# Other slots for the steps of a fused four-layer kernel, and the probability product ahead of the transpose on TensorE

## The edit

It alters entries of the three slot tables, so the order of instructions on the engines, and swaps two calls on TensorE: the product with V (`times_v`, head n - 3) is issued ahead of the transposes of the probabilities (`turn_p`, head n - 2). No instruction is added or taken away, and no tile, buffer or semaphore changes.

```diff
@@ -67,36 +67,36 @@
 
 LAG_T, LAG_V = 2, 3
 SLOTS = HEADS
-AT = {"x4": (30, 40), "ctx_spread": (17, 39), "ctx": (20, 36), "ctx_scale": (20, 36), "wo": (21, 37), "x5": (21, 38),
-      "inv5": (30, 40), "hn": (22, 39), "hn_turn": (24, 40), "hT": (23, 40), "x5b": (31, 51),
+AT = {"x4": (21, 43), "ctx_spread": (16, 41), "ctx": (20, 36), "ctx_scale": (20, 36), "wo": (21, 37), "x5": (21, 38),
+      "inv5": (21, 43), "hn": (22, 39), "hn_turn": (24, 40), "hT": (23, 40), "x5b": (38, 49),
       "w1": ((25, 26, 28, 29), (41, 42, 43, 45)), "h1": ((25, 26, 28, 29), (41, 42, 43, 45)),
-      "ff": ((26, 28, 29, 30), (42, 43, 45, 46)), "w2": ((31, 33, 33, 34), (47, 48, 49, 51)), "out": (35, 51),
-      "store": (51, 51), "prods_p": (1, 14), "prods": (1, 13), "diffs": (2, 15), "edges": (3, 15), "l0": (4, 17),
-      "x1": (5, 18), "relu": (5, 18), "x1_turn": (6, 20), "x1T": (6, 20), "res1": (7, 29), "down": (8, 21),
-      "hid": (8, 21), "expert": (9, 22), "expT": (8, 21), "up": (9, 23), "xs": (9, 23), "inv0": (11, 31),
-      "x2": (10, 24), "stat0": (10, 25), "avg0": (11, 26), "var0": (11, 27), "inv1": (13, 32), "x2_turn": (12, 28),
-      "aff0": (12, 28), "x2b": (13, 35), "y0": (12, 28), "w_in": (13, 29), "z": (14, 31), "avg1": (16, 32),
-      "var1": (16, 32), "inv2": (16, 38), "aff1": (17, 33), "y1": (17, 33), "w_out": (19, 35), "x3": (19, 36),
-      "inv3": (27, 39), "xn3": (20, 37), "x3_turn": (21, 37), "x4T": (22, 37), "q": (24, 39), "qf": (23, 39),
+      "ff": ((26, 27, 29, 30), (42, 43, 45, 46)), "w2": ((31, 33, 33, 34), (47, 48, 49, 51)), "out": (35, 51),
+      "store": (46, 52), "prods_p": (1, 14), "prods": (1, 13), "diffs": (2, 15), "edges": (3, 15), "l0": (4, 17),
+      "x1": (5, 18), "relu": (5, 18), "x1_turn": (6, 20), "x1T": (6, 19), "res1": (12, 17), "down": (8, 21),
+      "hid": (8, 21), "expert": (9, 22), "expT": (8, 21), "up": (9, 23), "xs": (9, 23), "inv0": (13, 25),
+      "x2": (10, 24), "stat0": (10, 25), "avg0": (11, 27), "var0": (11, 28), "inv1": (13, 30), "x2_turn": (12, 28),
+      "aff0": (12, 28), "x2b": (13, 27), "y0": (12, 28), "w_in": (13, 29), "z": (14, 31), "avg1": (16, 32),
+      "var1": (16, 32), "inv2": (15, 38), "aff1": (17, 33), "y1": (17, 33), "w_out": (19, 35), "x3": (19, 36),
+      "inv3": (18, 41), "xn3": (20, 37), "x3_turn": (23, 37), "x4T": (22, 37), "q": (24, 39), "qf": (23, 39),
       "q_split": (25, 40), "q_out": (25, 42), "k": (25, 40), "kf": (25, 40), "k_split": (26, 41), "k_out": (26, 41),
-      "v": (28, 45), "V": (29, 46), "mask": (20, 2)}
-AT_FIRST = {"s_trig": (1, 1), "s_onehot": (2, 2), "s_grid": (1, 1), "s_h1": (2, 2), "s_h2": (4, 4), "s_h2t": (5, 5),
-            "s_sel": (2, 2), "s_cond": (8, 8), "s_condt": (10, 10), "s_mask": (18, 18), "s_rows": (15, 15),
-            "x4": (32, 43), "s_fill": (1, 1), "s_bq": (16, 16), "s_w2": (34, 34), "prods_p": (0, 11),
-            "prods": (2, 4), "diffs": (2, 12), "edges": (2, 13), "l0": (2, 18), "x1": (3, 17), "relu": (3, 14),
-            "x1_turn": (3, 20), "x1T": (6, 15), "res1": (0, 21), "down": (4, 20), "hid": (6, 15), "expert": (5, 20),
-            "expT": (7, 15), "up": (6, 21), "xs": (5, 19), "inv0": (1, 24), "x2": (8, 20), "stat0": (8, 21),
-            "avg0": (13, 24), "var0": (9, 28), "inv1": (8, 28), "x2_turn": (14, 28), "aff0": (10, 29),
-            "x2b": (4, 25), "y0": (7, 31), "w_in": (15, 29), "z": (12, 31), "avg1": (15, 33), "var1": (13, 32),
-            "inv2": (11, 35), "aff1": (13, 33), "y1": (7, 33), "w_out": (18, 35), "x3": (17, 36), "inv3": (15, 39),
-            "xn3": (17, 37), "x3_turn": (20, 37), "x4T": (20, 37), "q": (21, 38), "qf": (20, 38),
-            "q_split": (26, 40), "q_out": (21, 42), "k": (23, 40), "kf": (20, 40), "k_split": (26, 41),
-            "k_out": (29, 42), "v": (28, 45), "V": (30, 45)}
-AT_LAST = {"ctx_spread": (19, 39), "ctx": (20, 42), "ctx_scale": (20, 35), "wo": (21, 42), "x5": (21, 40),
-           "inv5": (30, 48), "hn": (23, 42), "hn_turn": (24, 46), "hT": (23, 38), "x5b": (46, 55),
-           "w1": ((25, 27, 28, 29), (48, 50, 50, 57)), "h1": ((25, 26, 28, 29), (39, 49, 53, 54)),
-           "ff": ((26, 28, 29, 30), (43, 56, 56, 58)), "w2": ((31, 38, 42, 45), (59, 59, 61, 63)), "out": (62, 66),
-           "store": (77, 78)}
+      "v": (28, 45), "V": (29, 47), "mask": (20, 2)}
+AT_FIRST = {"s_trig": (1, 1), "s_onehot": (2, 2), "s_grid": (1, 1), "s_h1": (1, 1), "s_h2": (5, 5), "s_h2t": (6, 6),
+            "s_sel": (2, 2), "s_cond": (10, 10), "s_condt": (11, 11), "s_mask": (23, 23), "s_rows": (16, 16),
+            "x4": (30, 44), "s_fill": (0, 0), "s_bq": (17, 17), "s_w2": (24, 24), "prods_p": (0, 12),
+            "prods": (1, 11), "diffs": (1, 13), "edges": (3, 14), "l0": (2, 18), "x1": (3, 21), "relu": (5, 16),
+            "x1_turn": (4, 19), "x1T": (6, 16), "res1": (0, 18), "down": (4, 21), "hid": (6, 16), "expert": (5, 21),
+            "expT": (6, 16), "up": (7, 23), "xs": (6, 24), "inv0": (3, 23), "x2": (6, 24), "stat0": (6, 27),
+            "avg0": (10, 24), "var0": (10, 29), "inv1": (9, 27), "x2_turn": (13, 24), "aff0": (10, 29),
+            "x2b": (4, 28), "y0": (8, 25), "w_in": (14, 29), "z": (14, 29), "avg1": (17, 31), "var1": (18, 30),
+            "inv2": (13, 37), "aff1": (20, 33), "y1": (10, 33), "w_out": (18, 35), "x3": (22, 36), "inv3": (14, 37),
+            "xn3": (22, 37), "x3_turn": (22, 37), "x4T": (18, 37), "q": (23, 38), "qf": (19, 38),
+            "q_split": (25, 40), "q_out": (24, 41), "k": (23, 40), "kf": (24, 40), "k_split": (26, 41),
+            "k_out": (24, 41), "v": (24, 45), "V": (29, 45)}
+AT_LAST = {"ctx_spread": (15, 40), "ctx": (20, 36), "ctx_scale": (20, 38), "wo": (21, 36), "x5": (21, 39),
+           "inv5": (25, 43), "hn": (23, 40), "hn_turn": (24, 50), "hT": (23, 41), "x5b": (38, 70),
+           "w1": ((25, 26, 28, 29), (50, 52, 52, 55)), "h1": ((25, 26, 27, 29), (42, 47, 49, 49)),
+           "ff": ((26, 28, 28, 30), (43, 49, 58, 58)), "w2": ((31, 34, 44, 46), (60, 60, 61, 61)), "out": (79, 88),
+           "store": (78, 89)}
 SP_AT = {"front": (0, 7), "stacks": (1, 2, 9, 11), "mask": 6, "rows": (12, 3)}
 END = 2 * SLOTS
 STEPS = FB // 2
@@ -1379,8 +1379,8 @@
                     pe.wait_ge(stack_loaded[n // GROUP], (j + 1) * 16 * 2 * len(STACK_RUNS))
                 if n < HEADS:
                     scores(j, n)
+                times_v(lagged(j, n, LAG_V, with_back))
                 turn_p(lagged(j, n, LAG_T, with_back))
-                times_v(lagged(j, n, LAG_V, with_back))
 
             for s in (pv_mm, pt_tr, wo_mm):
                 pe.sem_inc(s, LEAD)
```

## The computation

```python
x = relu(x + dt * (0.5 * second_derivatives(B * x) - gradient(A * x)))          # layer 0
h = gelu(x @ down_W.T + down_b)                                                 # layer 1: adapter,
h = h @ expert_W[id].T + expert_b[id] + domain_emb[id]                          # one expert per sequence
x = layernorm_rows(h @ up_W.T + up_b + x) * gamma + beta
scale, shift = film(t)                                                          # layer 2
y = silu(scale * (layernorm_whole(x) * gamma2 + beta2) + shift) @ W_in + b_in
x = silu(scale * (layernorm_whole(y) * gamma2 + beta2) + shift) @ W_out + b_out + x
x = layernorm_rows(x) * (1 + ada_scale) + ada_shift                             # layer 3: attention,
q, k, v = x @ Wq + bq, x @ Wk + bk, x @ Wv + bv                                 # 16 heads of 16
p = softmax(where(mask, -inf, q @ k.T / 4 + attention_bias))                    # per head, 256x256
x = x + (p @ v) @ Wo + bo
h = layernorm_rows(x) * g2 + b2
x = x + gelu2(h @ W1 + b1) @ W2 + b_2                                           # 256 -> 1024 -> 256
```

## The kernel as it stood

| what | value |
|---|---|
| median of 3 runs | 981.03 us (980.82 to 981.24) |
| the profiled execution: its own time, its span | 981.03 us, 979.2 us |
| busy: PE, DVE, ACT, POOL | 89%, 78%, 75%, 24% |
| chain that ended last, by engine | PE 58%, DVE 19%, ACT 12%, issue 8%, DMA 2%, POOL 2% |
| PE busy in 50.00:75.00, in 75.00:100.00 | 18.63 us, 13.61 us |
| PE busy in each 110 us stretch from 180 to 840 | 102.72 to 102.78 us |
| PE busy in 930.00:955.00, in 955.00:980.00 | 20.82 us, 19.45 us |

### Profiler output for the unedited kernel

One profiled execution on the slowest core, in us unless ns is written; L12 is line 12 of the kernel. 1 busy time (PEld: TensorE's weight loads), 2 busy tenths in 40 slices (PEclk: granted clock), 3 DMA queues, 4 the chain that ended last, 5 costly groups with the idle time before them and its releaser, 6 DMA issues.

```text
span 979.2 us, 18085 instructions
## 1 busy us (share of the span) xinstructions
PE 875.9 (89%) x5643; PEld 665.9 (68%) x5731; DVE 766.4 (78%) x2375; ACT 730.5 (75%) x1901; POOL 237.9 (24%) x237
## 2 busy tenths in 40 slices
PE   8675878998999989998999989998999989999988
PEld 6353546776777766776777766776777767776766
DVE  7466787798797888798897888888897888867532
ACT  3133867978789787978789787978789787978672
POOL 1233123122232224122232223212232223111000
PEclk8677898999999999999999999999999999999999
DMA  9814553644436254643446253644546253544600
GB/s 251 232 46 123 152 162 98 173 132 113 140 124 178 82 161 119 167 131 115 143 124 178 82 161 120 161 127 117 145 130 179 81 159 121 145 135 138 171 7 22
DMA packets 133081, 130.88 MB, mean 134 GB/s; under 512 B 18265, under 2 KB 123481, under 8 KB 132969
## 3 DMA queue, kind: packets, MB, share of 16 engines
q1 hardware_dynamic: 101072, 111.49, 40.3%
q10 hardware_dynamic: 31914, 18.23, 6.6%
HBM read 112.61 MB, written 17.07 MB: 132 GB/s over the span
## 4 chain that ended last, share of the span: by engine, by line
PE 58%; DVE 19%; ACT 12%; issue 8%; DMA 2%; POOL 2%; SPq 0%; DVEq 0%; ACTq 0%; POOLq 0%
PE ff_ps L1319 11%; PE G L1115 7%; PE PT_ps L1345 7%; PE ctx_ps L1366 5%; PE scores_ps L1331 5%; DVE bias L904 4%; PE ff_ps L1300 4%; PE G L1200 3%; ACT Pr L1041 3%; PE G L1123 2%; PE scores_ps L1328 2%; PE ff_ps L1286 2%; ACT front L990 2%; PE G L1196 2%; ACT PT L1054 1%
## 5 line engine op out<-in xcount | busy, mean ns | idle before, releaser
L1041 ACT ACTIVATE Pr<-bias,nmax 128x256 f32<-128x256 f32 x512 | 256.2, 505 | 131.5 <-DVE nmax L904 130.6
L904 DVE CUSTOM_DVE_ANT_0 bias<-scores_ps,bias 128x256 f32<-128x256 f32 x512 | 196.2, 420 | 90.4 <-issue 44.2
L1345 PE MATMUL PT_ps<-ident,Pr 128*128 128x128 f32 x1024 | 155.9, 274 | 10.4 <-ACT PT L1054 10.4
L1054 ACT ACTIVATE PT<-PT_ps 128x512 f32<-128x512 f32 x256 | 148.9, 582 | 0.4 <-PE PT_ps L1345 0.4
L544 POOL TENSOR_TENSOR rstd<-var,half_neg 128x2 f32<-128x2 f32 (+1 forms) x64 | 40.4, 631 | 403.7 <-DVE var L669 247.4
L1345 PEld LDWEIGHTS PT_ps<-ident,Pr 128*128 128x128 f32 x1024 | 120.9, 141 | 17.2 <-ACT Pr L1041 12.3
L1300 PE MATMUL ff_ps<-ctxT,w 128*128 128x256 f32 x480 | 117.6, 388 | 11.0 <-ACT ffT L1028 10.2
L1319 PE MATMUL ff_ps<-w,ffT 128*128 128x256 f32 x480 | 114.3, 384 | 0.5
L1331 PE MATMUL scores_ps<-k_stack,q_stack 96*128 96x256 bf16 x512 | 99.7, 276 | 12.0 <-DMA k_stack<-part_dram 5.1
L1300 PEld LDWEIGHTS ff_ps<-ctxT,w 128*128 128x128 f32 x480 | 86.3, 190 | 31.3 <-ACT ffT L1028 18.0
L1041 ACT ACTIVATION_READ_ACCUMULATOR Pr<-bias,nmax 128x1 f32 x512 | 99.2, 194 | 0.0
(11 more groups left out here) (219 smaller groups left out, 1686.5 us busy)
## 6 DMA issues: line engine op xcount, KB each, us to landing
bias<-in_fside_Bx16xSxS_dram SPq DMA_DIRECT2D x256, 256.0 KB, 3.1
part_dram<-front ACTq DMA_DIRECT2D x32, 384.0 KB, 2.8
q_stack<-part_dram SPq DMA_DIRECT2D x32, 192.0 KB, 3.3
k_stack<-part_dram SPq DMA_DIRECT2D x32, 192.0 KB, 3.9
F<-in_x_dram SPq DMA_DIRECT2D x16, 256.0 KB, 3.7
ada<-rows_dram SPq DMA_DIRECT2D x16, 256.0 KB, 4.9
q_stack<-part_dram SPq DMA_DIRECT2D x32, 128.0 KB, 3.3
k_stack<-part_dram SPq DMA_DIRECT2D x32, 128.0 KB, 3.8
```

The lines of the kernel that those rows point to most:

```text
L904: nc.vector.tensor_tensor_reduce(out=t, in0=SP_[:, n % 2, q * S:(q + 1) * S], in1=t, scale=-1.0, scalar=BIG, op0=ALU.add, op1=ALU.min, acc ...
L1041: ins = nc.scalar.activation(Pr[:, n % PR, q, :], bias[:, n // CH % RING, 2 * (n % CH) + q, :], ACT.Exp, bias=nmax[:, n, q:q + 1], scale=-1.0,
L1054: nc.scalar.activation(PT[:, m % BATCH, :, :].rearrange("p c q -> p (c q)"), TP[:, m % 2, :], ACT.Identity).then_inc(pt_ok, 1)
L1345: ins = pe.transpose(TP[:, m % 2, c * S + q * P:c * S + (q + 1) * P], Pr[:, m % PR, q, c * P:(c + 1) * P], ident[:, :])
```

## Timing with the edit

The edit cost 0.6% of the run time.

The changed kernel took 987.52 us (median of 4 runs, 986.8 to 988.97), the kernel before 981.13 us (980.82 to 982.75) beside it. The ratio is 1.006, with a 95% interval of 1.0046 to 1.0074: slower by 6.4 us, where 5 us less had been forecast. The profiled execution took 987.85 us, with a span of 986.1 us.

A forecast was written before the change was run, and what follows sets the result against it. Dependent steps were taken to bound the kernel before the first head, then TensorE, busy 102.7 of every 110 us. The sum was 981.0 - 4.5 - 2 + 1.5 = 976.0 us, range 969 to 983.

The forecast's parts named there:

- The start gains 3.0 us: Start, GpSimd's chain to the first head: residual of sequence 1 ahead of both masks takes their 3.0 us off.
- The start gains another 1.5 us: Start, VectorE: statistics of sequence 1's second norm behind the splits of q and k take off about 1.5 us.
- ScalarE's scaling of w2 is hidden: Start, ScalarE: scaling w2 ahead of k's eviction fills time when ScalarE should be waiting for TensorE anyway.
- The feed-forward gate one slot earlier gives 2 us over the pairs: Steady pairs, VectorE: earlier gate of the second feed-forward piece removes half of one 0.6 us wait, about 2 us.
- The swap costs 1.5 us: Steady pairs, TensorE: product with V may wait 0.44 us longer for ScalarE's copy; 6 us at worst, 1.5 counted.
- the rival for slower: Product with V waits 0.44 us more in most of 64 batches, delaying exponentials: 20 us, about 990; slower 0.16.
- The tail keeps its order: Tail of the kernel: its order was expected to stay nearly the same, with no term in the sum.

## Review

### Why the prediction was wrong

The forecast was 976 us, 5 less than before, and the kernel took 987.52, 6.4 more. The main cause is an order on VectorE that the prediction did not look at. The new table for the first pair puts the eight large products and differences of the first sequence (5.1 us) ahead of six small operations (1.2 us) that make the one-hot rows of the expert numbers. In TensorE's queue the selection matmuls, which need those rows, stand ahead of the first derivative matmuls of layer 0, so the whole start waits. The derivatives began at 27.1 us instead of 22.5. With only this order put back the changed kernel took 983.34 us, 4.2 less than 987.52. With only this order put into the kernel before it took 984.08 us against 979.93 beside it (ratio 1.0034, 1.0011 to 1.0058). The second cause is the swap on TensorE. Alone it took 984.34 us against 981.17 (ratio 1.0031, 1.0004 to 1.0057). With both put back and every other new entry kept, the kernel took 979.45 us against 979.93 (ratio 0.9999, 0.998 to 1.0019), so the two account for the whole loss, to about 2 us.

Step by step:

- *The start gains 3.0 us, since GpSimd adds the bias to the residual of sequence 1 ahead of the two masks.* This step failed: it gained nothing. The masks did leave the chain. But VectorE's sum for sequence 1 also needs TensorE's matmuls with up_W, and in the kernel before these ended at 71.90 us, only 0.1 us ahead of the end of GpSimd's addition. From the start of GpSimd's reciprocal root to that sum it took 5.33 us before and 5.58 in the changed kernel. The four kernels that keep the old table for the first pair, but for the one-hot order in one of them, took 5.33 or 5.34 us, and the four with the addition moved 5.38 to 5.68. In these four, VectorE's two normalizing instructions took 2.03 us beside that addition, and 1.13 in the others.
- *The start gains another 1.5 us, since statistics of sequence 1 stand behind the splits.* Right: from that sum to the end of the splits of q and k it took 9.6 us instead of 11.0.
- *What was put at nothing:* the one-hot order, 4.6 us at the derivative matmuls. The chain that the prediction rests on begins at 67 us, behind the place where the loss arises. The derivative matmuls, with their inputs from VectorE ready at 23.0 us, started at 27.1, right behind the selection. The Trainium skill, page "PSUM — Partial Sum Buffer", section "Engine vs sequencer instructions", has it that the queues of ScalarE, VectorE and GpSimd are strict FIFO and that matmuls start in program order; the trace agrees.
- *ScalarE's scaling of w2 is hidden.* Right: it ran from 82.01 to 83.92 us, and ScalarE then still waited 0.25 us for TensorE's k.
- *The feed-forward gate one slot earlier gives 2 us over the pairs.* Wrong. With the table for all pairs alone, the two waits per pair of 0.6 us stayed as they were (5.8 us in ten waits over five pairs), and a pair took 110.49 us against 110.46. The transposes of the probabilities waited 3.6 instead of 5.8 us over the five pairs, and a new wait of 2.5 us in layer 2 took the place. One of the two feed-forward waits did go with the swap alone, where this gate had not moved.
- *The swap costs 1.5 us, at two batches of eight per pair and 0.44 us each.* The mechanism was right, and the count and so the size were too small. With the swap alone three batches of eight waited longer, two by 0.55 us and one, which had waited 0.88 us before, by 0.44: 1.5 us per pair, not 0.9. ScalarE's exponential now waits for the transposes too, which stand behind the waiting product (28 times in five pairs, 9.9 us, and not in the list of the kernel before). That this makes its next copies late, and the waits longer than 0.44 us, is likely but not shown. The feed-forward waits shrink by 0.4 us per pair, and 0.46 to 0.48 us per pair reach the end; what takes up the rest of the 1.5 us was not traced. Over everything behind the first sequence's heads, the five kernels without the swap average 821.7 us and the three with it 825.1: 3.4 us, not 1.5. This was the rival for slower, at a sixth of its strength of 20 us, and the forecast gave slower only 16%. The rival's own sum does not come out either: 981 + 20 - 6 is 995 us, not 990.
- *The tail keeps its order.* The tail took 27.3 us behind the last sequence's heads before and 27.4 after.

Still open is how the parts add up in the start. The first pair's table alone cost 0.66% (0.44 to 0.88) and the one-hot order alone 0.34% (0.11 to 0.58), yet the table's other entries cost nothing once the one-hot order was back and the swap out. Each start was profiled once, and programs that are the same up to the first scores reached them between 91.4 and 95.0 us; with the one-hot rows late it was 96.7 to 99.3 us. The granted clock in the first 180 us differs from kernel to kernel, and may carry the difference; no run here fixed it.

### What to carry to other kernels

When a table of slots moves a large operation across a small one, look up who waits for the small one and what stands behind that waiter in its own queue: 1.2 us of work on VectorE, put behind 5.1 us of other work, made matmuls that did not need it start 4.6 us later. Before counting a wait as gained, name the other inputs of the instruction that waits, with their times; here the matmuls ended only 0.1 us ahead of the addition that was to come 3.0 us sooner. Between two steps of one engine that both may go next, try first the one whose input has been ready longest, since a wait in front can hold up what stands behind it; here the other order cost 3.4 us.

### What the runs showed of the hardware

TensorE's clock made the late start dearer. The sixteen selection matmuls took 3.64 us in the changed kernel (1054 ns is the median of one), where TensorE had stood idle for 4.41 us ahead of them, and the granted clock from 22 to 24 us was 0.50, the 1.2 GHz level. They took 1.92 us (589 ns) with the one-hot rows in time in the otherwise changed kernel, at a clock of 1.00 from 16 to 20 us, the 2.4 GHz level. The kernel before lies between them, with 2.75 us at a clock of 1.00 from 16 to 18 us and 0.62 from 18 to 20. From 22 to 27 us the clock was 0.50 in all eight profiles, so the derivative matmuls that follow had the low clock with and without the change (0.51 from 27 to 32 us in the changed kernel).

The W_in matmuls of the first sequence show the clock again. The kernel has warming matmuls just ahead of them. Before, these ended just as the input became ready, W_in began at 52.93 us, and it ran at 379 ns each. In the changed kernel TensorE idled for 2.90 us between the two, the granted clock from 57 to 61 us was 0.50, and the eight took 3.80 us instead of 1.74. The Trainium skill, page "TensorE: Matmul & The Clock Gate", section "What's actually happening", has the idle array run at half rate, and these rows agree. A gap there did not always cost: with the one-hot order put back in the changed kernel TensorE idled for 1.90 us at the same place, and the median was 379 ns again, while with the first pair's table alone it idled for 1.98 us and the median was 431 ns. So what warming matmuls are worth to the work behind them has to be read from its own durations.

Where VectorE's two normalizing instructions ran beside GpSimd's addition of two f32 tiles of 128x512, they took 2.03 us together. They took 1.13 us where they ran beside the mask instructions, in four kernels each. Which of the two neighbours slows them, and how, no run here separates.

A program that starts the same way does not reach the same point at the same time. The kernel before, the one with the swap alone and the one with the new table for all pairs alone run the same instructions up to the first scores, and reached them at 94.2, 95.0 and 91.4 us. The five pairs in the middle, at a granted clock of 1.00, repeat to 0.05 us where the swap is the same.
